# Joints between the stages and paired count groups in a graph convolution and expert kernel

### What is the reference?

```python
def gcn_conv(z, W, b, row, col, n):              # 206,250 edges, 6,250 nodes, width 256
    deg = segment_sum(ones, col, n); dis = rsqrt(deg)
    msg = (z @ W)[row] * (dis[row] * dis[col])[:, None]
    return segment_sum(msg, col, n) + b
def batchnorm(z, g, bt):                         # over the nodes
    mu = z.mean(0); var = ((z - mu) ** 2).mean(0)
    return g * (z - mu) * rsqrt(var + EPS) + bt
z = layernorm(x)
z = batchnorm(relu(gcn_conv(z, W0, b0, ...)), g0, bt0)
z = batchnorm(relu(gcn_conv(z, W1, b1, ...)), g1, bt1)
x = x + z
# then a mixture of 16 experts, the best 2 for each row, hidden width 512
h = relu(layernorm(x) @ w1[e] + b1[e]);  y = x + sum_of_2(weight * (h @ w2[e] + b2[e]))
out = x + (layernorm(y) * gamma + beta)
```

### What was edited?

- The kernel's two `any_sums` paths stand ahead of the stage that makes the sums (build, product), not behind it.
- The norm stages are gone as stages: their instructions (`norm_vector`, `norm_scalar`, unchanged) stand at the end of the build and the product block. One of the two `renew` barriers between the sums goes.
- The first 4 pairs of one-hots of the build stage are made by VectorE within the input stage, one operation in every second row block from block 10 on.
- In the build stage the groups q and q+1 stand back to back on TensorE, followed by 12 or 13 sums, then the chunks of both places. ScalarE evicts both groups, then does tails, then bytes. The tail is moved by some places, and its statistics fall into the next step, so that there is one step more. Chunks begin in the fifth place of a gathered tile, not in the third.
- The bytes of the first two tiles of the product stage are loaded in the projection, and the first tile is widened there.
- The second bias of the experts (2 MB, a broadcast) is loaded in the route stage, behind the 8 MB of second weights, not in the gate stage.

The diff, cut to its core:

```diff
                         last.then_inc(s_mv, 1)
+                    if 10 <= b < 10 + 4 * AHEAD:
+                        q = (b - 10) // 4
+                        if b % 4 == 2:
+                            key_onehots(dve, m.key1[q], m.keyT[:, q * 8:q * 8 + 8], m)
+                        if b % 4 == 0:
+                            lo_onehots(dve, m.lo1[q], m.loT[:, q * 8:q * 8 + 8], m)
...
-                    for t in range(NN + 2):
-                        a, k = t - 2, edge_tail(t)
+                    for t in range(NN + 3):
+                        a, k, was = t - 2, edge_tail(t), edge_tail(t - 1)
                         for q in range(GROUPS):
-                            if t < NN:
+                            if AHEAD <= t * GROUPS + q < NN * GROUPS:
                                 wait(dve, s_group, t * GROUPS + (q - AHEAD + 1))
                                 blocks = slice(t * UNITS + q * 8, t * UNITS + q * 8 + 8)
-                                key_onehots(dve, key1[q % AHEAD], m.keyT[:, blocks])
-                                lo_onehots(dve, lo1[q % AHEAD], m.loT[:, blocks])
-                            for n in chunks_at(t, q):
+                                key_onehots(dve, m.key1[q % AHEAD], m.keyT[:, blocks], m)
+                                lo_onehots(dve, m.lo1[q % AHEAD], m.loT[:, blocks], m)
+                            for n in chunks_at(t, q, 4):
                                 gather_onehot(dve, n, m, g, s)
                             if 1 <= t <= NN and q in BY_VECTOR:
                                 if q == BY_VECTOR[0]:
@@ -874,35 +881,37 @@
                                 byte_room(dve, t - 1, q)
                                 first, end = eighth(q)
                                 dve.tensor_copy(bytes_[q % BYTES][:, 0:end - first, :], counts[(t - 1) % 2][:, first:end, :].bitcast(F32)).then_inc(s_byte_v, 1)
-                            if q == 1 and k is not None:
+                            if q == 1 and was is not None:
+                                stream_stats(dve, was, m, s)
+                            if q == 5 and a >= 1:
+                                stream_stats(dve, a - 1, m, s)
+                            if q == 5 and k is not None:
                                 stream_add(dve, k, m, s)
-                            if q == 3 and k is not None:
-                                stream_stats(dve, k, m, s)
-                            if q == 5 and a >= 0:
+                            if q == 7 and 0 <= a < NN:
                                 if a == 0:
                                     dve.wait_ge(s_zeroed, 16)
                                 stream_add(dve, a, m, s)
-                            if q == 7 and a >= 0:
-                                stream_stats(dve, a, m, s)
+                    dve.wait_ge(s.stats, 2 * NT)
+                norm_vector(dve, m, norm)
 
...
                 with when(pe, m, GOOD):
-                    for t in range(NN + 2):
-                        a, k = t - 2, edge_tail(t)
-                        for q in range(GROUPS):
-                            if t < NN:
-                                pe.wait_ge(s_one, t * (2 * GROUPS) + 2 * (q + 1))
-                                wait(pe, s_ev, t * GROUPS + (q - RING + 1))
-                                for v in range(2):
-                                    for c in range(4):
-                                        last = pe.matmul(group_ps[q % RING][:, 4 * v + c, 0:KEYS], lo1[q % AHEAD][:, v, :, c],
-                                                         key1[q % AHEAD][:, 2 * v + c // 2, :, c % 2], start=True, stop=True)
-                                last.then_inc(s_group, 1)
-                            if 1 <= t <= NN:
-                                first, end = eighth(q)
-                                b = t - 1
-                                if q == 0:
+                    for t in range(NN + 3):
+                        a, b, k = t - 2, t - 1, edge_tail(t)
+                        for pair in range(0, GROUPS, 2):
+                            for q in (pair, pair + 1):
+                                if t < NN:
+                                    pe.wait_ge(m.onehots, t * (2 * GROUPS) + 2 * (q + 1))
+                                    wait(pe, s_ev, t * GROUPS + (q - RING + 1))
+                                    for v in range(2):
+                                        for c in range(4):
+                                            last = pe.matmul(group_ps[q % RING][:, 4 * v + c, 0:KEYS], m.lo1[q % AHEAD][:, v, :, c],
+                                                             m.key1[q % AHEAD][:, 2 * v + c // 2, :, c % 2], start=True, stop=True)
+                                    last.then_inc(s_group, 1)
+                            if 0 <= b < NN:
+                                first, end = eighth(pair)[0], eighth(pair + 1)[1]
+                                if pair == 0:
                                     pe.wait_ge(s_ev, t * GROUPS)
                                     wait(pe, s.z, s.place[b - 2] + 1 if b >= 2 else 0)
                                 for h in range(first, end):
@@ -910,51 +919,54 @@
                                                      start=(h == 0), stop=(h == NT - 1))
                                 if end == NT:
                                     last.then_inc(s.sum, 1)
-                            for n in chunks_at(t, q):
-                                gather_sum(pe, n, m, g, s)
-                            if q == 2 and k is not None:
+                            for q in (pair, pair + 1):
+                                for n in chunks_at(t, q, 4):
+                                    gather_sum(pe, n, m, g, s)
+                            if pair == 2 and k is not None:
                                 stream_transpose(pe, k, m, s)
-                            if q == 6 and a >= 0:
+                            if pair == 6 and 0 <= a < NN:
                                 stream_transpose(pe, a, m, s)
 
...
             @block.scalar
             def _(act):
                 with when(act, m, GOOD):
-                    for t in range(NN + 2):
+                    for t in range(NN + 3):
                         a, k = t - 2, edge_tail(t)
-                        for q in range(GROUPS):
-                            if q == 0 and k is not None:
-                                stream_low(act, k, m, s)
-                            if q == 4 and a >= 0:
-                                stream_low(act, a, m, s)
+                        for pair in range(0, GROUPS, 2):
                             if t < NN:
                                 r = t % 2
-                                if q == 0:
+                                if pair == 0:
                                     wait(act, s.sum, t - 1)
                                     wait(act, s_byte, (t - 1) * by_scalar)
                                     wait(act, s_byte_v, (t - 1) * len(BY_VECTOR))
-                                act.wait_ge(s_group, t * GROUPS + (q + 1))
-
-                                act.activation(counts[r][:, :, q * 16:(q + 1) * 16].rearrange("p h (v d) -> p h v d", d=BD),
-                                               group_ps[q % RING][:, :, 0:KEYS].rearrange("p v (h d) -> p h v d", d=BD),
-                                               ACT.Copy).then_inc(s_ev, 1)
-                            if 1 <= t <= NN and q not in BY_VECTOR:
-                                r = (t - 1) % 2
-                                if q == 0:
-                                    act.wait_ge(s_ev, t * GROUPS)
-                                byte_room(act, t - 1, q)
-                                first, end = eighth(q)
-                                act.activation(bytes_[q % BYTES][:, 0:end - first, :], counts[r][:, first:end, :].bitcast(F32), ACT.Copy).then_inc(s_byte, 1)
-                            if q == 2 and k is not None:
+                                for q in (pair, pair + 1):
+                                    act.wait_ge(s_group, t * GROUPS + (q + 1))
+                                    act.activation(counts[r][:, :, q * 16:(q + 1) * 16].rearrange("p h (v d) -> p h v d", d=BD),
+                                                   group_ps[q % RING][:, :, 0:KEYS].rearrange("p v (h d) -> p h v d", d=BD),
+                                                   ACT.Copy).then_inc(s_ev, 1)
+                            if pair == 0 and a >= 1:
+                                stream_relu(act, a - 1, m, s)
+                            if pair == 0 and k is not None:
+                                stream_low(act, k, m, s)
+                            if pair == 2 and 0 <= a < NN:
+                                stream_low(act, a, m, s)
+                            if pair == 4 and k is not None:
                                 stream_relu(act, k, m, s)
-                            if q == 6 and a >= 0:
```

(144 more changed lines are left out.)

61 lines of the change are left out of this document (15 added, 46 removed).

### Where does the old version spend its time?

One profiled execution on the slowest core, in us unless ns is written; L12 is line 12 of the kernel. 1 busy time (PEld: TensorE's weight loads), 2 busy tenths in 40 slices (PEclk: granted clock), 3 DMA queues, 4 the chain that ended last, 5 costly groups with the idle time before them and its releaser, 6 DMA issues. The chain is left out here.

```text
span 2188.3 us, 37236 instructions
## 1 busy us (share of the span) xinstructions
PE 1883.8 (86%) x11530; PEld 1555.7 (71%) x11530; DVE 1179.3 (54%) x3302; ACT 963.3 (44%) x1748; POOL 1288.8 (59%) x1119
## 2 busy tenths in 40 slices
PE   1588999999999999779999999995627999999940
PEld 1466777777777777568887788884527999999940
DVE  6766767777777775533334333333665333333348
ACT  0365666666666665632222222223613444444434
POOL 5464556667565654037777777773432666666634
PEclk9988999999999999899999999997958999999975
DMA  4477666667666665767777777775977888888868
GB/s 99 131 276 251 186 190 189 191 195 212 189 193 187 184 189 172 271 245 246 246 246 249 246 255 250 246 224 164 267 227 165 217 208 214 216 208 214 214 168 256
DMA packets 270249, 464.62 MB, mean 212 GB/s; under 512 B 37870, under 2 KB 170508, under 8 KB 269924
## 3 DMA queue, kind: packets, MB, share of 16 engines
q0 software_dynamic: 82976, 229.58, 41.4%
q1 hardware_dynamic: 186908, 231.78, 31.6%
q10 hardware_dynamic: 168, 0.83, 0.2%
HBM read 356.61 MB, written 111.88 MB: 214 GB/s over the span
## 5 line engine op out<-in xcount | busy, mean ns | idle before, releaser
L778 POOL DMA_INDIRECT edge_rows_b<-h_rows,edge_src x360 | 431.6, 1199 | 263.3 <-PE edge_sum_ps_b L796 216.2
L778 POOL DMA_INDIRECT edge_rows_p<-h_rows,edge_src x360 | 396.8, 1102 | 237.6 <-DMA h_rows<-h 90.1
L909 PE MATMUL sum_ps_b<-h,counts 128*128 128x512 f32 x1911 | 521.7, 409 | 0.0
L1425 PE MATMUL sum_ps_p<-h,wide 128*128 128x512 f32 x1911 | 487.8, 393 | 11.1 <-DVE wide L1339 11.1
L1425 PEld LDWEIGHTS sum_ps_p<-h,wide 128*128 128x128 f32 x1911 | 356.2, 188 | 84.1 <-DVE wide L1339 11.5
L909 PEld LDWEIGHTS sum_ps_b<-h,counts 128*128 128x128 f32 x1911 | 338.1, 190 | 57.6
L938 ACT ACTIVATE counts<-group_ps 128x784 fp32r<-128x784 f32 x312 | 257.7, 826 | 205.0 <-PE group_ps L899 204.0
L1953 POOL DMA_INDIRECT moe_sums<-ye,slot_target x114 | 181.5, 1592 | 93.7 <-DVE ye L2026 92.8
L1990 PE MATMUL ye_ps<-ew,hidT 128*128 x912 | 215.6, 379 | 0.0
L852 DVE TENSOR_TENSOR lo_onehot<-iota,loT 128x1024 bf16<-128x1024 f16 x312 | 212.9, 682 | 0.0
L899 PEld LDWEIGHTS group_ps<-key_onehot,lo_onehot 128*128 128x128 bf16 x2496 | 142.4, 116 | 87.0 <-issue 34.6
(11 more groups left out here) (289 smaller groups left out, 2671.7 us busy)
## 6 DMA issues: line engine op xcount, KB each, us to landing
expert_w<-in_L_ffn_w SPq DMA_DIRECT2D x114, 512.0 KB, 4.3
bytes_in<-counts SPq DMA_DIRECT2D x39, 784.0 KB, 7.2
counts<-count_bytes SPq DMA_DIRECT2D x273, 96.0 KB
h_rows<-h SPq DMA_DIRECT2D x48, 512.0 KB, 4.2
y_parts<-moe_sums SPq DMA_DIRECT2D x48, 256.0 KB, 3.4
ew<-in_L_ffn_w SPq DMA_DIRECT2D x4, 2048.0 KB, 19.7
moe_sums<-z_b POOLq DMA_DIRECT2D x1, 6784.0 KB, 24.2
z_t<-zt_b SPq DMA_DIRECT2D x49, 128.0 KB
```

The costliest lines, as they stand in the source:

```text
L778: pool.indirect_dma_start(out=g.rows[n % GROWS][:], out_offset=None, in_=m.hrows, in_offset=bass.IndirectOffsetOnAxis(ap=m.edge_src[:, k, ...
L909: last = pe.matmul(sum_ps[b % 2][:], counts[b % 2][:, h, :], m.h[:, h, :, :].rearrange("p a d -> p (a d)"), start=(h == 0), stop=(h == NT ...
L1425: last = pe.matmul(sum_ps[t % 2][:], counts[t % 2][:, h, :], m.h[:, h, :, :].rearrange("p a d -> p (a d)"), start=(h == 0), stop=(h == NT ...
```

### How fast was the old version?

| what | value |
| --- | --- |
| time, median of 3 (range) | 2190.34 us (2185.36 to 2191.42) |
| the profiled execution, its time and its span | 2190.08 us, 2188.3 us |
| TensorE busy | 1883.8 us (86%) |
| VectorE, ScalarE, GpSimd busy | 1179.3 us (54%), 963.3 us (44%), 1288.8 us (59%) |
| steady build stage (250 to 500 us): TensorE, VectorE, ScalarE busy | 249.22, 182.10, 160.26 of 250 us, granted clock 1.00 |
| one eviction of a count group by ScalarE | 826 ns |
| first 8 groups of the build stage | 159.2 to 168.1 us, one in 1.08 us, granted clock 0.50 |
| projection (888 to 941 us) | DMA engines 94% busy, 336 GB/s |
| route stage (1605 to 1640 us) | DMA engines 99% busy, TensorE busy 4.85 us |

### What did the forecast say?

Two limits were taken to alternate: TensorE busy without a gap in the steady first sum stage, and TensorE waiting for a chain at the joints. Savings 9 + 2 + 3 + 3 + 2 + 4 = 23 us gave about 2167 us, between 2150 and 2182.

### Did it help?

The kernel now needs 0.71% more time.

The changed kernel takes 2208.79 us, median of 3 (2204.37 to 2208.8), against 2190.34 us: ratio 1.0071, 95% interval 1.004 to 1.0103. It is slower; 2167 us was predicted.

What follows compares the result with a forecast made beforehand.

Steps and rivals of the forecast that it cites:

- Pairing saves 0.06 us a pair: First sum stage (build): halving switches into and out of count groups gives back 0.06 us for each of 156 pairs, 9 us.
- VectorE and ScalarE keep their work, so nothing new should stop TensorE: Steady part of the first sum stage: unchanged work on both engines, so no new TensorE stops; no loss was priced.
- The way to the slower side: Back-to-back groups, two PSUM buffers: TensorE waits for 0.83 us evictions, 0.2 us a pair (31 us), about 2198 us; slower 0.05.
- Input to build, 2 us net: Joint before build: four prepared one-hot pairs save about 5 us; general path costs 2 us, one-hots inside input 1 us.
- Build to projection, 3 us: Joint after build: the 4.25 us ahead of the constants (general path, clearing, barriers) shrink, clearing remains; 3 us saved.
- Projection to product: Joint before product: 11.13 us wait mostly goes, 7 us; general path costs 2 us, 1.6 MB of loads 3 us; net 2 us.
- Gate, 3 and 4 us: Gate: joint shrinks as at build to projection, 3 us; moving the 2 MB bias load removes most of 4.86 us, 4 us.

### Why was the prediction wrong?

2167 us was forecast, between 2150 and 2182 us, and 2208.79 us was measured. The main cause of the slower time is in the build stage. It got 15.3 us longer (728.3 for 713.0 us), although the pairs make its matmuls some 23 us cheaper. VectorE and ScalarE share a ring of four byte buffers, and a step has eight places, one for each count group. Since ScalarE evicts two groups before it turns to the bytes, and VectorE comes to them sooner, VectorE reaches its copy for place 4 before the store of place 0, which has the same buffer, has landed: its waits for these stores grow from 10.7 to 167.1 us. VectorE takes up what stands behind that copy only after it, so the add of a gathered tile and the next one-hots are late, and TensorE stands still for the add: 20.3 us in nine waits where it had none, and a granted clock of 0.67 instead of 1.00 in the stretch behind one. With only that add moved ahead of the copies the stage takes 708.0 us; with the ring split between the two engines as well, with a fifth buffer, 694.0 us and the whole kernel 2174.8 us, that is 0.9915 [0.9898, 0.9932] of the time before. Two smaller causes follow it: loads and widening put into a full projection, +6.5 us net with the joint behind it, and a product stage that is 7.1 us longer, most likely by 128 bytes of constants that shift its buffers.

Step by step:

- *Pairing saves 0.06 us a pair, 9 us in all.* The mechanism is right, the term was too small. Two places took 4.46 us before (2.11 with one chunk, 2.35 with two), the same work in a pair takes 4.31 us: 0.15 us a pair, 23 us for 156. Where the waits are cured the stage is 24.1 us shorter than before (688.9 us, with the add moved, the ring split and the chunks begun in the third place again).
- *VectorE and ScalarE keep their work, so nothing new should stop TensorE.* This is the step that failed: it put the waits of the build stage at nothing, and they cost some 38 us. The amount of work is the same; its order isn't, and the sums of busy time (182 and 160 of 250 us) can't show that. The diff did show the regrouped copies of ScalarE, and `byte_room` which waits for buffer q mod 4, whoever filled it.
- *The way to the slower side: TensorE waits for ScalarE's evictions, with two PSUM buffers, 0.2 us a pair.* The side was the right one and the reason wasn't: in the whole build stage TensorE waits 0.6 us for evictions, in two pieces, and the stage was cured with the same two PSUM buffers.
- *Input to build, 2 us net.* No gain is shown. The first group starts 1.3 us sooner, but among kernels with the same code up to there that start varies by 2 to 5 us. It comes after a wait of 6.10 us that the jump over the general path ends (5.94 us for a one-hot before), so the path takes the place of the one-hots. The prepared pairs gain nothing in the first groups either: VectorE comes out of the jump with its first operation at 160.08 us, 2.2 us behind the first group, and makes the fifth pair only then. The first 8 groups took 9.6 us against 8.9.
- *Build to projection, 3 us.* 2.6 us: the wait ahead of the norm's constants falls from 4.25 to 0.24 us, and some of it comes back behind them, where the clearing now stands: from the last of the constants to the issue of the first load of the projection it is 2.0 us (892.09 to 894.12 us), before 0.65 us (882.25 to 882.90 us).
- *Projection to product: 7 us saved, less 2 for the general path and 3 for the loads.* It cost 6.5 us instead of giving 2. The wait ahead of the sums fell by 4.2 us, not 7. The general path moved ahead of the product stage, alone in the kernel before, adds 0.2 us there, because it hides behind the wait for the bytes: VectorE idles 5.67 us instead of 2.35 before its first instruction and then waits that much less. In the changed kernel the bytes are there, and the jump over the path is what ends TensorE's 6.97 us. So it may be why the wait fell by less than forecast; the kernel wasn't run without it. The early bytes were priced too low: the projection grew by 10.7 us. The tiles of the projection stand behind the 1.6 MB in the queues, for which TensorE waits 6.15 us in one piece, and the widening stands ahead of two later tiles in VectorE's and ScalarE's programs, for which it waits 2.36 and 1.66 us; the widening wasn't priced at all. With loads and widening back in the product stage the projection takes 51.9 us, and projection and joint 63.6 us, in place of 71.0.
- *Gate, 3 and 4 us.* From the last product transpose to the end it is 6.3 us shorter (686.4 for 692.7 us), against 7. Up to the start of the route stage 8.1 us are saved, and from there on 1.9 us are lost. Six more kernels with the same instructions from there on, one trace each, take 681.9 to 684.2 us, and the kernel before, once more, 693.7 us, so the saving is rather 8 to 12 us than 6.3.
- *The product stage wasn't in the sum.* The prediction gave it no change. It has the same matmuls and takes 551.7 us for 544.6. With the general path ahead and nothing else it takes 545.5 us; with 128 unused bytes ahead of its buffers 554.4 us. That the shift is enough to slow it is shown; that the changed kernel is slow by the shift alone is inferred from the same pace (354 and 355 matmuls in 80 us, 360 before), since the changed kernel wasn't run with the shift taken out. With the byte loads and `h` where they were, its row buffers begin at the same byte as in the padded kernel, and the stage takes 552.8 us.

The terms, corrected by the runs: pairs −23, waits and slow clock of the build stage +38 (what is left of its 15.3), input −1.3, build to projection −2.6, projection and joint +6.5, product +7.1, the rest −6.3: +18.4 us, beside the +18.7 us of the spans. These are the differences of one trace each, and the first isn't clear of the spread. An estimate from the waits of TensorE gives the 38 us directly: 20.3 us ahead of the nine adds, 9 times 1.3 us of slow matmuls behind them, 3.1 us more for one-hots, 1.1 us more for gathered rows and 2.2 us more at the last tail, 38 us together; and the three cures took 39.4 us off the stage (728.3 to 688.9).

TensorE's clock behind the waits is what the Trainium skill, "TensorE: Matmul & The Clock Gate", section "What's actually happening", describes: the throttled state is the default and activity releases it. The trace agrees, with a granted clock of 1.00 ahead of the 2.21 us gap and 0.67 behind it.

### What carries over to other kernels?

Before regrouping the work of an engine, list what each of its outputs shares (a ring of buffers, a queue) with another engine, and what stands behind each such wait in the other's program: an engine that is 54% busy can still hold up the one that sets the time. Give each producer buffers of its own, and put what the critical engine needs ahead of what waits for a store. A load moved into a stage that already waits for loads delays by its place in the queue, not by its share of the bandwidth, and what processes it delays by its place in its engine's program. A cost that is measured where it hides behind another wait (0.2 us for the general path) says nothing of what it costs once that wait is gone.

### What did the hardware show?

- 128 bytes a partition that nobody reads, ahead of the buffers of the product stage, make its back-to-back matmuls slower: 6 sums and a chunk take 1.63 us where they took 1.58 (233 and 226 ns a matmul), the stage 554.4 us (one trace) where it took 544.6 to 545.5 us (three traces). The shifted starts are legal: the Trainium skill, "SBUF — State Buffer", section "Operand start alignment", lets an operand start at any multiple of its element size, and the shifted kernels here agree. What the shift costs in time is what these runs measured. The effect has been seen with a shift to a multiple of 128 that isn't one of 256; other shifts weren't run.
- Taking away one of two rounds between the bfloat16 count matmuls of 98 columns and the float32 sums of 512 columns saved 0.15 us for the same 31 matmuls. What in the round costs it (type, width, PSUM buffer) wasn't separated.
- An idle TensorE is paid for again behind the gap: a gap of 2.21 us was followed by 5.10 us, at a mean granted clock of 0.67, for as many matmuls as took 3.80 us at 1.00.
